# A counting sort of edges on one core: one sweep over both key lists, with ScalarE making two of three selections

### What does this kernel compute?

```python
neigh_sum = jax.ops.segment_sum(x[src], dst, num_segments=N)
...
# layer 2: both directions and a loop at every node
src = jnp.concatenate([s0, d0, loop])
dst = jnp.concatenate([d0, s0, loop])
...
seg_max = jax.ops.segment_max(scores, dst, num_segments=num_nodes)
exp = jnp.exp(scores - jax.lax.stop_gradient(seg_max)[dst])
denom = jax.ops.segment_sum(exp, dst, num_segments=num_nodes)
...
out = jax.ops.segment_sum(messages, dst, num_segments=num_nodes)
```

### Which lines change?

The edges are padded to 25,088 with key N (sorted last), so a tile has 128 edges and there are 196 of them. Edge words are now loaded in the prologue over ScalarE's queue, four neighbouring words to a lane, and a padded copy of the keys is written to device memory. The sort goes once over the tiles and treats both lists in each: two pairs of one-hots, two running counts, three look-ups, three scatters. The selections on the first look-up stay on VectorE. On the other two, TensorE adds 2^17 at the entry to be selected (a matmul of a scaled identity and the quotient one-hot), and ScalarE takes Relu(x - 2^17) with a sum. The record's first six words lie so that both `rec_c` entries are slices of the `rec_d` record.

```diff
+            @block.scalar
+            def _(act):
+                act.wait_ge(cleared, 1)
...
+                        act.dma_start(word[:, 0:whole * TPC].rearrange("p (g t) -> p g t", t=TPC),
+                                      A[name][0:whole * CH].rearrange("(g p t) -> p g t", p=128, t=TPC))\
+                           .then_inc(edges_loaded, 16)
...
+                act.wait_ge(edges_loaded, 16 * n)
...
-                    pool.dma_start(T.ends[:, 0, part(0)], edges(A["dst"])[:, part(0)]).then_inc(dst_loaded, 16)
...
+                for j in range(g.TT):
+                    pool.indirect_dma_start(T.nv[:, j:j + 1], None, node_vec,
...
-        self.LE = 125
-        self.GT = 4
-        self.TT = E // self.LE
+        self.LE, self.GT = 128, TPC
         self.ED = -(-E // CH) * CH
         self.EC = -(-2 * E // CH) * CH
+        self.TT = self.ED // self.LE
...
+                    for k in range(2):
+                        sp.dma_start(key_row[:, c.slot, k, :], edges(T.keys[k]).partition_broadcast(128))\
+                          .then_inc(keys_landed[c.slot], 16)
...
+                        for i, (table, lo, hi, bound) in enumerate(((T.rec_c, W_DST, W_DST + 2, bound_c),
+                                                                    (T.rec_d, 0, REC, bound_d),
+                                                                    (T.rec_c, W_SRC, W_SRC + 2, bound_c))):
+                            pool.indirect_dma_start(table, bass.IndirectOffsetOnAxis(ap=at[:, c.slot, i, t:t + 1], axis=0),
+                                                    out_d[:, c.slot, t, lo:hi], None, bounds_check=bound, oob_is_err=False)\
                                 .then_inc(scattered[c.slot], 16)
...
+                    for k in range(2):
+                        last = mm(ps_run[k][:, 0:NQ], oh_lane[:, s, k, :], oh_quot[:, s, k, :],
+                                  start=False, stop=True, skip_group_check=True)
+                    last.then_inc(updated, 1)
...
+                    dst_row, src_row = (oh_row[:, gr.slot, k, t:GE:GT] for k in range(2))
+                    mm(here[0], dst_row, running[:, c.slot % 2, 0, :], start=True, stop=True)
+
+                    mm(here[1], dst_row, base[:, 1, :], start=True, stop=False)
+                    mm(here[1], lift[:, :], oh_quot[:, s, 0, :], start=False, stop=True)
+                    mm(here[2], src_row, running[:, c.slot % 2, 1, :], start=True, stop=False)
+                    mm(here[2], lift[:, :], oh_quot[:, s, 1, :], start=False, stop=True).then_inc(looked, 1)
...
+                        for k in range(2):
+                            last = ac(junk_a[:, k, :], ps_look[1 + k][done.slot % 2][0:LE, 0:NQ], ACT.Relu,
+                                      bias=less[:, 0:1], accum_out=found_a[:, gr.slot, k, t:t + 1])
+                        last.then_inc(summed, 1)
...
+                    dve.wait_ge(looked, c.count())
+                    v.tensor_tensor_reduce(junk[:, c.slot % 2, :], ps_look[0][c.slot % 2][0:LE, 0:NQ],
+                                           oh_quot[:, c.slot % 4, 0, :], 1.0, rank[:, gr.slot, 0, t:t + 1], ALU.mult, ALU.add,
+                                           found[:, t:t + 1]).then_inc(selected, 1)
...
+                    v.tensor_copy(at[:, gr.slot, 0, :], found[:, :])
+                    v.tensor_tensor(at[:, gr.slot, 1, :], found[:, :], found_a[:, gr.slot, 0, :], ALU.subtract)
+                    v.tensor_tensor(at[:, gr.slot, 2, :], rank[:, gr.slot, 1, :], found_a[:, gr.slot, 1, :], ALU.add)
+                    here = cols(words[:, :, :], c, GT)
+                    v.tensor_copy(out_d[:, gr.slot, :, 0:6], here)
+                    dve.drain().then_inc(rec_ready, 1)
```

More of the change, by code:

```diff
@@ L297, in _ @@
                 load(tcn[:, :], A["L3_gnn_time_coeff"].partition_broadcast(128))
+            @block.scalar
+            def _(act):
+                act.wait_ge(cleared, 1)
+                whole = g.E // CH
+                rest = g.E - whole * CH
+                n = 0
+                with nc.allow_non_contiguous_dma(reason="four words per edge lane"):
+                    for word, name in ((T.ends[:, 0, :], "dst"), (T.ends[:, 1, :], "src"), (T.kind[:, :], "edge_type_64"),
+                                       (T.ew[:, :], "edge_weight")):
+                        act.dma_start(word[:, 0:whole * TPC].rearrange("p (g t) -> p g t", t=TPC),
+                                      A[name][0:whole * CH].rearrange("(g p t) -> p g t", p=128, t=TPC))\
+                           .then_inc(edges_loaded, 16)
+                        n += 1
+                        if rest:
+                            act.dma_start(word[0:rest // TPC, whole * TPC:whole * TPC + TPC],
+                                          A[name][whole * CH:g.E].rearrange("(p t) -> p t", t=TPC)).then_inc(edges_loaded, 16)
+                            n += 1
+                    for k, name in enumerate(("dst", "src")):
+                        act.dma_start(T.keys[k, 0:g.E].rearrange("(a n) -> a n", n=g.E // 100),
+                                      A[name].rearrange("(a n) -> a n", n=g.E // 100)).then_inc(edges_loaded, 16)
+                        n += 1
+                    if g.ED > g.E:
+                        act.dma_start(T.keys[0:2, g.E:g.ED].rearrange("(a k) e -> a k e", a=1), tail[:, :, :])\
+                           .then_inc(edges_loaded, 16)
+                        n += 1
+                act.wait_ge(edges_loaded, 16 * n)
             @block.gpsimd
             def _(pool):
+                nc.gpsimd.memset(T.ends[:, :, :], g.N)
+                nc.gpsimd.memset(T.kind[:, :], 0)
+                nc.gpsimd.memset(T.ew[:, :], 0.0)
+                nc.gpsimd.memset(T.nv[:, :], 0.0)
+                nc.gpsimd.memset(tail[:, :, :], g.N)
+                pool.drain().then_inc(cleared, 1)
                 for n in ("ident", "identb", "heads16", "heads32", "sel_sh", "sel_sh0", "pick16"):
@@ L489, in _ @@
                 node_vec = A["node_vec"].rearrange("(n a) -> n a", a=1)
[L491 to L499, removed]
-                    pool.dma_start(T.ends[:, 0, part(0)], edges(A["dst"])[:, part(0)]).then_inc(dst_loaded, 16)
[L501 to L514, removed]
+                for j in range(g.TT):
+                    pool.indirect_dma_start(T.nv[:, j:j + 1], None, node_vec,
+                                            bass.IndirectOffsetOnAxis(ap=T.ends[:, 0, j:j + 1], axis=0),
+                                            bounds_check=bound, oob_is_err=False).then_inc(nv_fetched, 16)
                 pool.wait_ge(nv_fetched, 16 * g.TT)
-                pool.wait_ge(words_loaded, 16 * 3 * (g.TT // GN))
             @block.tensor
@@ L660, in __init__ @@
         self.NQ = -(-N // 128)
-        self.LE = 125
-        self.GT = 4
-        self.TT = E // self.LE
-        assert E % self.LE == 0 and self.TT % (2 * self.GT) == 0
+        self.LE, self.GT = 128, TPC
         self.ED = -(-E // CH) * CH
         self.EC = -(-2 * E // CH) * CH
+        self.TT = self.ED // self.LE
+        assert E % TPC == 0 and self.EC == 2 * self.ED
 class Tables:
@@ L673, in build_sort @@
 def build_sort(nc, g, w, T, A):
-    N, E, NQ, LE, GT, TT = g.N, g.E, g.NQ, g.LE, g.GT, g.TT
+    N, NQ, LE, GT, TT = g.N, g.NQ, g.LE, g.GT, g.TT
     GE = GT * LE
     RING = 2 * GT
+    BIG = float(1 << 17)
     with ExitStack() as ctx:
         P = Phase(nc, ctx, "sort")
-        ends, kind, ew, nv = T.ends, T.kind, T.ew, T.nv
+        words = P.sb("words", [LE, TT, 6], I32)
         part = P.sb("part", [LE, 2 * TT], I32)
-        key = P.sb("key", [LE, 2 * TT])
-        lane = P.sb("lane", [LE, 2 * TT])
-        quot = P.sb("quot", [LE, 2 * TT])
+        key = P.sb("key", [LE, 2, TT])
+        lane = P.sb("lane", [LE, 2, TT])
+        quot = P.sb("quot", [LE, 2, TT])
         iota_q = P.sb("iota_q", [128, NQ], F16)
@@ L692, in build_sort @@
         below = P.sb("below", [128, 128])
+        lift = P.sb("lift", [128, 128], BF16)
+        less = P.sb("less", [128, 1])
         zeros = P.sb("zeros", [128, NQ])
@@ L697, in build_sort @@
         row_pre = P.sb("row_pre", [128, 2])
[L698 to L703, removed]
-        junk = P.sb("junk", [LE, 2, NQ])
[L705 to L710, removed]
+        running = P.sb("running", [128, 2, 2, NQ])
+        oh_lane = P.sb("oh_lane", [LE, 4, 2, 128], BF16)
+        oh_quot = P.sb("oh_quot", [LE, 4, 2, NQ], BF16)
+        key_row = P.sb("key_row", [128, 2, 2, GE], I32)
+        lane_row = P.sb("lane_row", [128, 2, GE], I32)
+        oh_row = P.sb("oh_row", [128, 2, 2, GE])
+        junk = P.sb("junk", [LE, 2, NQ])
+        junk2 = P.sb("junk2", [LE, 2, LE])
+        junk_a = P.sb("junk_a", [LE, 2, NQ])
+        rank = P.sb("rank", [LE, 2, 2, GT])
+        found = P.sb("found", [LE, GT])
+        found_a = P.sb("found_a", [LE, 2, 2, GT])
+        at = P.sb("at", [LE, 2, 3, GT], I32)
         out_d = P.sb("out_d", [LE, 2, GT, REC], I32)
```

(174 more changed lines are left out.)

124 lines of the change are left out of this document (21 added, 103 removed).

### What did one profiled run look like?

The page is one execution under the profiler, slowest core; times in us unless marked ns, Lnnn a source line. Parts: engine busy times, 40 slices in busy tenths (PEclk is TensorE's granted clock), DMA queues, the critical chain, the costliest instruction groups (busy, mean ns, idle before and its releaser), DMA issues. The chain is left out here.

```text
span 5946.6 us, 80546 instructions
## 1 busy us (share of the span) xinstructions
PE 4100.9 (69%) x16666; PEld 2703.1 (45%) x16666; DVE 4008.9 (67%) x14863; ACT 2677.3 (45%) x6837; POOL 3941.7 (66%) x3628
## 2 busy tenths in 40 slices
PE   4777778666666579988687755555555555588886
PEld 2555552222222245544366645555555555344443
DVE  3555549777788768777555537777777777477776
ACT  3666650111122246665455534444444444355554
POOL 3454530677765577777677767777777777477775
PEclk9888879889888779888877765555555555688888
DMA  4666650122221177776433323333333332122221
GB/s 70 137 138 133 136 117 4 23 27 29 28 34 32 30 186 206 190 190 176 112 85 90 92 64 75 75 76 75 76 75 75 75 75 72 36 50 48 49 47 35
DMA packets 882113, 496.91 MB, mean 84 GB/s; under 512 B 569701, under 2 KB 786298, under 8 KB 881870
## 3 DMA queue, kind: packets, MB, share of 16 engines
q1 hardware_dynamic: 747150, 269.45, 19.7%
q0 software_dynamic: 134720, 225.09, 17.0%
HBM read 271.63 MB, written 251.10 MB: 88 GB/s over the span
## 5 line engine op out<-in xcount | busy, mean ns | idle before, releaser
L1067 POOL DMA_INDIRECT x<-l_out,l_to x784 | 796.0, 1015 | 288.9 <-issue 226.2
L1061 POOL DMA_INDIRECT l_xs<-x,l_of x588 | 619.8, 1054 | 271.5 <-issue 172.7
L805 POOL DMA_INDIRECT rec_c<-sort_out_c,sort_at_c x400 | 479.8, 1199 | 404.8 <-issue 288.7
L866 ACT ACTIVATE sort_running<-sort_run 128x391 f32<-128x391 f32 x399 | 198.4, 497 | 807.0 <-PE sort_run L837 807.0
L1777 PE MATMUL l_ps_cols<-l_pick,l_over 128*128 128x4 f32 x784 | 180.8, 301 | 544.6 <-DVE l_y L1946 542.4
L1061 POOL DMA_INDIRECT l_xd<-x,l_of x392 | 420.6, 1073 | 119.5 <-issue 118.0
L1061 POOL DMA_INDIRECT l_other<-row,l_of x392 | 397.3, 1014 | 129.5 <-issue 118.7
L1777 PEld LDWEIGHTS l_ps_cols<-l_pick,l_over 128*128 128x128 f32 x784 | 220.5, 341 | 560.4 <-issue 502.0
L1061 POOL DMA_INDIRECT l_own<-row,l_of x392 | 391.9, 1000 | 119.4 <-issue 119.4
L848 PE MATMUL sort_look<-sort_running,sort_oh_row 128*125 128x391 f32 x800 | 416.7, 609 | 0.0
L837 PE MATMUL sort_run<-sort_oh_quot,sort_oh_lane 125*128 125x391 bf16 x400 | 157.6, 394 | 363.5 <-DVE sort_oh_quot L886 362.2
(11 more groups left out here) (384 smaller groups left out, 13312.6 us busy)
## 6 DMA issues: line engine op xcount, KB each, us to landing
row<-iso_row SPq DMA_DIRECT2D x98, 544.0 KB, 5.9
l_f_row<-row SPq DMA_DIRECT2D x48, 1024.0 KB
x<-l_f_y SPq DMA_DIRECT2D x96, 512.0 KB, 4.8
iso_x_in<-x SPq DMA_DIRECT2D x98, 256.0 KB
x<-iso_x SPq DMA_DIRECT2D x98, 256.0 KB
x_slot<-l_out SPq DMA_DIRECT2D x49, 256.0 KB, 2.8
x<-l_out,l_to POOLq DMA_INDIRECT x784, 2.3
l_xd<-x_slot SPq DMA_DIRECT2D x49, 256.0 KB
```

The lines of the kernel that those rows point to most:

```text
L805: pool.indirect_dma_start(T.rec_c, bass.IndirectOffsetOnAxis(ap=at_c[:, c.slot, t:t + 1], axis=0), out_c[:, c.slot, t, :], None, bounds_ch ...
L1061: pool.indirect_dma_start(out[:, c.slot, t, :], None, table, bass.IndirectOffsetOnAxis(ap=self.of[:, c.slot, which, t:t + 1], axis=0), bou ...
L1067: pool.indirect_dma_start(table, bass.IndirectOffsetOnAxis(ap=self.to[:, c.slot, t:t + 1], axis=0), rows[:, c.slot, t, :], None, bounds_ch ...
```

### How long did it take before?

| what | before |
| --- | --- |
| median of runs | 5938.83 us (5925.45 to 5940.6) |
| profiled execution | 5948.33 us, span 5946.6 us |
| PE, DVE busy | 69%, 67% |
| POOL, ACT busy | 66%, 45% |
| mean granted TensorE clock | 0.754 |
| scatters of the sort | 600 |

### What happened to the run time?

New time over old: 0.9646, so faster.

The kernel takes 5728.79 us (median of 5722.48 to 5733.88) where it took 5939.09 us in the same comparison: a ratio of 0.9646, 95% interval 0.9627 to 0.9665.

The account below looks back on a forecast made before the run. The prediction took GpSimd's scatter issues to bound the sort's first pass and the new sweep. Saving about 133 us less some 8, plus 10 for the prologue: 5939 - 125 + 10 = 5824, taken as 5822 us, range 5765 to 5890.

Parts of the forecast that it names:

- the term of the sum for the new sweep: Sort after the change: one sweep of 196 x 3 = 588 scatters at 1.509 us, 887 us or 18.1 us per group.
- the claim that GpSimd stays the limit: New sweep: GpSimd's scatter issues set the pace at 18.1 us per group of four tiles; other engines should fit under it.
- The two old passes: Sort before: first pass 400 issues, about 604 us; second 300 + 116 = 416 us with waits for VectorE; about 1020 us.
- 10 for the prologue: Prologue: 25,000 more short packets beside a DMA share of 0.42 in its 90 us, estimated at 10 us more.
- 8 for the longer first group: Start of the new sweep: filling a longer first group costs some 8 us, taken off the 133 us saved.
- that estimate: VectorE in the new sweep: one selection of 0.56 us traded for more one-hots and a rank, 12 to 13 us per group.
- The strongest way to no gain: Sweep: TensorE long at its low clock, 5.5 us a tile, 1080 us, kernel about 6009 us; slower by over 0.3%: 0.07.

### Why the forecast had the direction right and the size wrong

**The main cause.** The sort's sweep is limited by GpSimd's issues of scatters, and two things made it shorter together: one pass in which GpSimd waits for VectorE only once, at its start, and a cheaper issue. An issue over 125 lanes takes 1.19 us, one over 128 lanes 0.98 us, plus a gap of 0.30 us either way. With the whole change but tiles of 125 edges the kernel took 5871.8 us; with tiles of 128 it takes 5728.8 us. Tiles of 128 are thus worth 143 of the 210 us. In the traces the sort ends 146 us earlier by them: about 118 us by the cheaper issue, 18 us by 12 issues fewer, and 11 us by an earlier start.

**The step that failed** is the term of the sum for the new sweep, 588 issues at 1.509 us = 887 us. The count was right and so was the claim that GpSimd stays the limit; the price was carried over from scatters of 125 lanes. Measured, it is 1.323 us per issue and a sweep of 778 us, 109 us less than that term. That is more than the 93 us by which the forecast of 5822 us missed, because another term was off the other way. The two old passes were put at 604 + 416 = 1020 us and took 603 + 398 = 1001 us. The 416 us were 300 us for 200 issues with their gaps plus 116.1 us of waits; but only 111.6 us of those lie in the second pass, and each of the 47 waits there takes the place of a gap of 0.30 us, which was thus counted twice (14 us). The start was forecast well: the first scatter comes 16 us later, where 18 were counted (10 for the prologue, 8 for the longer first group), and the first stage begins 11 us later.

Even at the price that it assumed the forecast was too hopeful. With tiles of 125 edges the change gave 67 us; with the 18 us for 12 issues fewer that makes 85 of the 117 us forecast.

**Why 128 is cheaper than 125.** In one kernel, gathers over eight lane counts took 0.947 to 0.997 us for 64, 112 and 128 lanes, 1.06 to 1.07 us for 120 and 126, 1.264 us for 125, 1.379 us for 124 and 2.603 us for 127. The price follows the largest divisor of the count up to 16 (16, 15 or 14, 5, 4, 1), not the count. The Trainium skill, "DMA: Bandwidth & Descriptors", section "Why a DMA increments its semaphore by 16 and not by 1", states that the number of engines a DMA is split over is the largest number up to 16 that divides the sizes of both sides' slowest dimension. The traces agree with it, though their packets name no engine. A scatter of 125 lanes leaves its rows in 5 DMA packets of 25, one of 128 lanes in 16 packets of 8. Every issue makes 16 such shares, the rest of them with single words, and each share has lanes / divisor entries (rows or words): 400 entries in all at 125 lanes, 128 at 128, 2032 at 127. The dearer issues fit an estimate of 0.8 to 1.0 ns for each entry more (0.81 for the scatters; 0.84, 0.98 and 1.04 for gathers of 127, 125 and 124 lanes). That GpSimd's time is spent on these entries is inferred from this fit. It leaves 0.075 us open at 120 lanes, which make 128 entries as well.

**It could be read beforehand.** The page before had the scatters of 125 lanes at a mean of 1199 and 1192 ns and gathers of `node_vec` at 1272 ns, while the layers' gathers and scatters of 128 lanes, with rows much longer, stood at 1000 to 1088 ns. Three of these groups (busy us, mean ns):

```profile
L507 POOL DMA_INDIRECT w_nv<-node_vec,w_ends x200 | 254.3, 1272 | 60.9 <-issue 60.9
...
L1061 POOL DMA_INDIRECT l_own<-row,l_of x392 | 391.9, 1000 | 119.4 <-issue 119.4
...
L1067 POOL DMA_INDIRECT row<-l_out,l_to x196 | 213.3, 1088 | 68.1 <-issue 56.1
```

Same engine, same kind of instruction, two prices: the change was about to move one group into the other class.

**The two parts need each other.** The lanes alone, in the old two passes, gave 69 us (5869.9 us); the single sweep alone, with 125 lanes, gave 67 us (5871.8 us); both give 210 us, 74 more than the two added. In the old passes with the cheaper issue, GpSimd's waits for VectorE's records rose from 116 to 161 us: VectorE set the pace of the second pass, with one scatter per tile, and began to hold up the first. In the single sweep every tile brings three scatters, so VectorE is ahead and the whole cheaper price arrives.

**ScalarE's selections were right but not needed.** The forecast needed VectorE below GpSimd's pace and put ScalarE's help into that estimate. With all three selections on VectorE the kernel took 5726.8 us against 5728.8: no difference. VectorE had the time: in 550 us of the sweep its busy time rose from 382 to 506 us, and its waits for the next keys all but went.

**The strongest way to no gain did not come.** It was TensorE at its low clock for the whole sweep, about 5.5 us a tile. The granted clock between 1250 and 1680 us was 0.92 on the mean, so most of the time at the higher of its two levels, and a group of four tiles took GpSimd's 15.9 us, 4.0 us per tile.

### What carries over to other kernels?

Where GpSimd's indirect issues set the pace, give each one a lane count that 16 divides (64, 112 and 128 were measured here), and pad with indices out of bounds rather than issue 125 or 127 lanes. Before a duration is carried over to a changed shape, look for the same instruction at the new shape elsewhere in the same trace. And when two engines take turns as the limit in two passes, think of merging the passes: here the cheaper issue was worth 69 us in two passes and 118 us in one.

### What did the runs show that was not expected?

A gather of 127 lanes took 2.603 us, 2.6 times one of 128.

The edge words were loaded as single words beside the first stage and are now loaded ahead of it. Windows of that stage, before:

```profile
100.00:800.00 700.00, 548.84 (x2435) 404.99 (x2434) 363.75 (x1558) 447.98 (x1653) 352.28 (x225) 0.85 0.64 137
```

and after:

```profile
100.00:800.00 700.00, 548.10 (x2424) 403.98 (x2423) 365.72 (x1566) 447.59 (x1652) 187.74 (x186) 0.85 0.39 134
```

The DMA engines' busy share fell from 0.64 to 0.39 and GpSimd's busy time from 352 to 188 us, with no effect on the stage: TensorE got through 2435 matmuls before and 2424 after in the same 700 us. The high DMA share was no limit here, though a third of its packets (15,357 of 48,769) were under 512 bytes. The stage itself only moved. Its first products, before and after (min/median/max ns, first and last start):

```profile
L531 PE MATMUL iso_ps_z<-w_WZ,iso_xT x784: 379/472/796, 77.5 to 852.9; 128*128 128x256 f32 x196
...
L545 PE MATMUL iso_ps_z<-w_WZ,iso_xT x784: 379/472/796, 88.8 to 863.1; 128*128 128x256 f32 x196
```

So loading the words ahead made the stage start 11 us later and no shorter. That the later start comes from these loads fits the 25,116 packets that ScalarE's queue moved in the first 90 us; no run put the loads back beside the stage.
